# Attention's output projection as seven block products, with x in another basis

## The chip, the cores and the metric

One Trainium2 chip, one of its cores. The metric is the device time of one execution in microseconds, the lower the better.

## The reference

Two layers on 2048 tokens of width 512, in float32: a block-sparse linear map and a routed bias mix (layer 0), then attention and a gated feed-forward (layer 1), each behind a norm and added to x. The change is in attention's last line:

```python
x = x + attention(layernorm(x))
# in attention, 8 sequences of 256 tokens, 32 query heads of 128, 8 key and value heads:
scores = einsum('bhqd,bhkd->bhqk', q, k) * scale      # causal
out = einsum('bhqk,bhkd->bhqd', softmax(scores), v)
return out.reshape(b, s, H * D) @ Wo.T                # 4096 -> 512
```

## The kernel before

Every float32 product is made from parts: an operand is split into a high part (ScalarE, `hi_part`, line 68) and a low part (`lo_part`, line 73, VectorE or GpSimd), and three matmuls (high by high, low by high, high by low; `PASSES`) add up in PSUM.

`attention` (line 1387) runs over 32 units u. A unit is one pair of sequences and one group of four query heads that share a key and value head; b = 0, 1 is the sequence. Two units make a set n of four sequences (n = u // 2); four units make one group of heads g, for which Wq and Wo are loaded anew. Even u are first pairs, odd u second pairs. The order of work on each engine is written out by hand, one list for each engine (`first_pair`, `second_pair`, `last_pair` in `act_program`, `dve_program` and `pe_program`, a loop in `pool_program`); each engine works in that order and semaphores tie them together.

In a unit TensorE makes the scores of four heads for each b (`scores`), VectorE adds the mask and takes the row maximum (`score`), ScalarE the exponentials, VectorE the inverse sums, GpSimd the scaling (`normalize`). TensorE turns the probabilities in three blocks for each b (`flip`), into the PSUM banks of the scores; ScalarE and VectorE split them (`prob_hi`, `prob_lo`). `values` multiplies by V, in two halves of tokens, into `ps_o`; `out_hi` (ScalarE) and `out_lo` (VectorE) split the result. `output` (matmul in line 2039) multiplies by Wo: for each (u, b) two token tiles, each 4 heads x 3 parts of 512 columns, into one bank of `ps_q` each, and `add` (line 1779) adds the bank to x.

Between these runs Q of the next set, already a 2x2 block product with seven products P1 to P7, each in two halves (`product`, line 1977): second pairs run P1, P6, P2, P7 and P4, first pairs P5 and P3. Its weights need sums S1 to S4 of the raw blocks (`QueryWeights.make`, GpSimd, lines 302 to 310), and its token operands come back from DRAM through SP's queue (`TokenOperands.load`). `ps_q` is shared by Q and the outputs, bank by bank. The room of the raw weights serves Wq and Wo in turn, and holds partial results of Q.

At the start of attention the first token operands are stored to DRAM (`store_first`) while ten half products run; the slots of S1 and S4, the keys and the values lie in the room of operands that are used or stored by then.

## Time and profile before

| | us |
|---|---|
| median of 3 runs (1640.36 to 1641.25) | 1640.48 |
| the profiled execution | 1640.91 |
| its span, first to last instruction | 1639.0 |
| TensorE busy | 1611.7 |
| VectorE, ScalarE, GpSimd busy | 1157.3, 893.1, 704.0 |
| one set (two units) in attention | 63.84 |

Times are microseconds from the start of the span. A matmul's recorded length holds its way through the pipeline, so neighbours overlap; what one costs is the distance from its start to the next start. The windows view gives busy time of each engine in a stretch; the chain of waits goes back from the last instruction to whatever released each one; the timeline gives single instructions, with the idle time ahead of each and its releaser in brackets.

### The profile page before, as it was taken

What the parts mean: (1) busy time and instruction counts of PE and PEld (TensorE: products, weight loads), DVE (VectorE), ACT (ScalarE), POOL (GpSimd) and SP (SyncE); (2) the same over time, 40 slices, a digit from 0 to 9 for tenths busy, and PEclk for the clock granted to TensorE, in tenths of its full rate; (3) what the DMA queues carried; (4) which work ended last, traced back from release to release, by engine and by line L of the source; (5) the groups of instructions that cost most, each with busy time, mean ns of one, the idle gap of its engine ahead of it and who ended that gap; (6) DMA issues with size and microseconds to landing.
All of it is one profiled execution on the core that took longest, in us unless ns stands there. A gap on an engine that the chain in (4) does not pass through costs nothing.

```text
span 1639.0 us, 26345 instructions
## 1 busy us (share of the span) xinstructions
PE 1611.7 (98%) x8270; PEld 1358.8 (83%) x8270; DVE 1157.3 (71%) x3012; ACT 893.1 (54%) x2424; POOL 704.0 (43%) x1147
## 2 busy tenths in 40 slices
PE   8999998999999999999999999999998999999999
PEld 7887876888888888888888888888887888888887
DVE  7985655677676676776676667667667688778676
ACT  4887555466556555555655655556546543435432
POOL 6862014154144234324414424325316397718752
PEclk9999999999999999999999999999999999999999
DMA  5014665825425434444354255245320111103111
GB/s 174 20 34 153 240 243 209 293 87 193 167 82 179 168 117 167 144 153 168 114 182 168 79 191 169 91 172 170 122 91 26 58 53 65 40 24 99 65 65 52
DMA packets 117305, 208.31 MB, mean 127 GB/s; under 512 B 8688, under 2 KB 28144, under 8 KB 115120
## 3 DMA queue, kind: packets, MB, share of 16 engines
q1 hardware_dynamic: 117168, 206.64, 36.9%
q8 instruction: 68, 1.11, 0.3%
q14 instruction: 69, 0.57, 0.1%
HBM read 170.95 MB, written 35.65 MB: 126 GB/s over the span
## 4 chain that ended last, share of the span: by engine, by line
PE 90%; DVE 4%; ACT 2%; issue 1%; DMA 1%; POOL 1%; SPq 0%; DVEq 0%; ACTq 0%; POOLq 0%
PE ps_q L2039 21%; PE ps_q L1977 18%; PE f_ps_r L2526 11%; PE ps_o L2019 8%; PE f_ps_y L2550 7%; PE ps_s L1995 5%; PE ps_s L2007 5%; PE ps_s L1993 3%; PE kv_banks L1362 2%; PE kv_banks L855 2%; PE kv_banks L1346 2%; PE f_ps_r L2510 1%; PE kv_banks L1353 1%; PE kv_banks L1078 1%; PE kv_banks L1071 1%
## 5 line engine op out<-in xcount | busy, mean ns | idle before, releaser
L2039 PE MATMUL ps_q<-kv_w_hi,o_hi 128*128 128x512 f32 x512 | 202.1, 395 | 0.7 <-issue 0.7
L2039 PE MATMUL ps_q<-kv_w_lo,o_hi 128*128 128x512 f32 x512 | 199.7, 390 | 0.0
L2039 PE MATMUL ps_q<-kv_w_hi,o_lo 128*128 128x512 f32 x512 | 199.6, 390 | 0.0
L73 POOL TENSOR_TENSOR h_lo<-v_raw,h_hi 128x512 fp32r<-128x512 f32 x32 | 41.4, 1293 | 339.8 <-ACT h_hi L68 339.8
L1578 ACT ACTIVATE prob<-prob,neg_max 128x128 f32<-128x128 f32 x256 | 100.3, 392 | 151.0 <-DVE neg_max L1749 151.0
L1521 POOL TENSOR_SCALAR prob<-prob,inv_sum 128x128 f32<-128x128 f32 x256 | 95.3, 372 | 176.4 <-DVE inv_sum L1754 176.4
L1779 DVE TENSOR_TENSOR x<-ps_q,x 128x512 f32<-128x512 f32 x128 | 88.1, 689 | 111.8 <-PE ps_q L2039 111.8
L68 ACT ACTIVATE o_hi<-ps_o 128x512 fp32r<-128x512 f32 x128 | 76.3, 596 | 142.6 <-PE ps_o L2019 142.6
L73 DVE TENSOR_TENSOR o_lo<-ps_o,o_hi 128x512 fp32r<-128x512 f32 x128 | 88.2, 689 | 69.3 <-ACT o_hi L68 69.2
L1977 PE MATMUL ps_q<-h_hi,kv_w_hi 128*128 128x512 f32 x320 | 127.8, 399 | 0.0
L1580 ACT ACTIVATE prob<-prob,neg_max 128x256 f32<-128x256 f32 x256 | 126.8, 496 | 0.0
L1977 PE MATMUL ps_q<-h_lo,kv_w_hi 128*128 128x512 f32 x320 | 125.2, 391 | 0.0
L1977 PE MATMUL ps_q<-h_hi,kv_w_lo 128*128 128x512 f32 x320 | 125.1, 391 | 0.0
L1522 POOL TENSOR_SCALAR prob<-prob,inv_sum 128x256 f32<-128x256 f32 x256 | 122.6, 479 | 0.0
L2039 PEld LDWEIGHTS ps_q<-kv_w_lo,o_hi 128*128 128x128 f32 x512 | 96.1, 188 | 20.2
L2039 PEld LDWEIGHTS ps_q<-kv_w_hi,o_hi 128*128 128x128 f32 x512 | 96.2, 188 | 19.5 <-issue 0.9
L2039 PEld LDWEIGHTS ps_q<-kv_w_hi,o_lo 128*128 128x128 f32 x512 | 96.2, 188 | 18.7
L2007 PEld LDWEIGHTS ps_s<-ident,prob 128*128 128x128 f32 x768 | 92.0, 141 | 21.0 <-POOL prob L1522 3.1
L2526 PE MATMUL f_ps_r<-h_hi,kv_w_hi 128*128 128x512 f32 x280 | 109.1, 390 | 0.0
L2007 PE MATMUL ps_s<-ident,prob 128*128 128x128 f32 x768 | 105.8, 274 | 3.2 <-POOL prob L1522 2.5
L2526 PE MATMUL f_ps_r<-h_lo,kv_w_hi 128*128 128x512 f32 x280 | 108.9, 389 | 0.0
L2526 PE MATMUL f_ps_r<-h_hi,kv_w_lo 128*128 128x512 f32 x280 | 108.9, 389 | 0.0
(255 smaller groups left out, 4769.7 us busy)
## 6 DMA issues: line engine op xcount, KB each, us to landing
h_hi<-operand_scratch SPq DMA_DIRECT2D x105, 512.0 KB, 4.2
...
```

The source lines that it names most:

```text
L73: return dve.tensor_tensor(parts[LO], src, parts[HI].bitcast(F32), ALU.subtract)
L1521: pool.tensor_scalar(prob[:, b, h, 0:P], prob[:, b, h, 0:P], inv_sum[:, b, h, 0:1], 1.0, ALU.mult, ALU.mult)
L1522: pool.tensor_scalar(prob[:, b, h, P:3 * P], prob[:, b, h, P:3 * P], inv_sum[:, b, h, 1:2], 1.0, ALU.mult, ALU.mult).then_inc(normed, 1)
L1578: act.activation(prob[:, b, h, 0:P], prob[:, b, h, 0:P], ACT.Exp, scale=-1.0, bias=neg_max[:, b, h, 0:1], accum_out=row_sum[:, b, h, 0:1])
L1580: act.activation(prob[:, b, h, P:3 * P], prob[:, b, h, P:3 * P], ACT.Exp, scale=-1.0, bias=neg_max[:, b, h, 1:2], accum_out=row_sum[:, b, ...
L1779: dve.tensor_tensor(x[:, t, :], ps_q[:, half, :], x[:, t, :], ALU.add).then_inc(y_read, 1)
L1977: done = pe.matmul(ps_q[:, i, :], left[s][:, c, i * HEAD:(i + 1) * HEAD], right[t][:, c, :], start=(c == 0 and m == 0), stop=(c == 1 and m ...
L2007: done = pe.transpose(ps_t[:, (b + blk) % 2, h * P:(h + 1) * P], prob[:, b, h, blk * P:(blk + 1) * P], ident[:, :])
L2019: done = pe.matmul(ps_o[:, half, :], v[i][:, 2 * b + tile, :], prob_t[j][blk], start=(n == 0 and m == 0), stop=(n == len(blocks) - 1 and m ...
L2039: done = pe.matmul(ps_q[:, half, :], o[b][i][:, half, h, :], wo[j][:, h, :], start=(h == 0 and m == 0), stop=(h == GROUP - 1 and m == 2))
L2526: last = pe.matmul(bank(kind, k, name), stationary[a], feed.operand(right)[b][:, c, :], start=(c == 0 and m == 0), stop=(c == 1 and m == 2))
L2550: last = pe.matmul(ps_y[:, t % 4, :], inner[m, n][a][:, t % 4 * P:(t % 4 + 1) * P], down[m][b], start=(m == 0 and i == 0), stop=(m == chun ...
```

## The change

The output projection of a pair (u, b) becomes a 2x2 block product: rows are the two token tiles, the inner dimension is two halves of two heads, the columns two halves of 256. Seven products of 2 heads x 3 parts x 256 columns are made (`OUT_ORDER`). Their left factors are A11, A12 and A22 of the attention's result and its sums S1, S2, S4 and D, made for each pair by VectorE (`out_second`) and GpSimd (`out_early`, `out_sum`), split by ScalarE and GpSimd; the raw sums lie in `prob`. The right factors are B11, B21, B22 of Wo and T1 to T4, made once for a group by GpSimd (`OutputWeights.make`, `make_last`). x is held with its outer quarters changed (`change_basis`), so that products are added to it without further sums; VectorE adds in four pieces (`take`). At the end GpSimd changes x back (`make_plain`), and the feed-forward's first adds wait for it.

The second b's outputs now run in the next unit, between its two sets of scores. V and K, and the slots of S1, T2, T4 and T1, get other rooms; the block B22 is stored with the first ones.

```diff
-        self.slots += [[w[:, c:c + 1, 0:PAIR].rearrange("p a (k n) -> p (a k) n", k=2) for w in h3] for c in (0, 2)]
+        self.slots += [[w[:, c:c + 1, at:at + PAIR].rearrange("p a (k n) -> p (a k) n", k=2) for w in h3] for c, at in ((0, PAIR), (2, 0))]
...
-        elif name == "S1":
-            act.wait_ge(self.q_done, self.products("P1", 1, 0))
-            operands.await_first_stored(act)
         elif name == "S4":
...
+OUT_ORDER = ("P5", "P1", "P7", "P2", "P4", "P6", "P3")
+OUT_FACTORS = {"P1": ("A11", "B11"), "P7": ("D", "T3"), "P5": ("S1", "T1"), "P2": ("A12", "B21"), "P6": ("S2", "T2"), "P3": ("S4", "B22"), "P4": ("A22", "T4")}
+OUT_GIVEN, OUT_MADE = ("B11", "B21", "B22"), ("T1", "T3", "T2", "T4")
+    SLOT = {"B11": 0, "B21": 1, "B22": 2, "T3": 3, "T1": 4, "T2": 5, "T4": 6}
...
+        flat = [[w[:, at_wo + n * HID:at_wo + (n + 1) * HID] for w in whole] for n in range(4)]
+        flat += [[w[:, c:c + 1, at:at + PAIR].rearrange("p a n -> p (a n)") for w in h3] for c, at in ((1, 0), (3, 0), (2, PAIR))]
...
+    def hi(self, act, name, g):
+        if name in OUT_GIVEN:
+            act.wait_ge(self.query.raw_loaded, 32 * g + 32)
+        else:
+            act.wait_ge(self.made, 8 * g + OUT_MADE.index(name) + 1)
...
+        hi_part(act, [w[:, :, :] for w in self.operand(name)], self.block(name)).then_inc(self.hi_done, 1)
+    def given_lo(self, dve, name, g):
+        dve.wait_ge(self.hi_done, self.hi_count(name, g))
+        lo_part(dve, [w[:, :, :] for w in self.operand(name)], self.block(name)).then_inc(self.lo_done, 1)
+    def make(self, pool, g):
+        n = 8 * g
+        pool.wait_ge(self.lo_done, 3 * g + 1)
+        pool.tensor_tensor(self.block("T1"), self.block("B12"), self.block("B11"), ALU.subtract).then_inc(self.made, 1)
+        pool.wait_ge(self.made, n + 1)
+        pool.tensor_tensor(self.block("T3"), self.block("B12"), self.block("B22"), ALU.subtract).then_inc(self.made, 1)
...
-        eng.wait_ge(self.step_stored[0], 32 * 4 + 32 * 2)
+        eng.wait_ge(self.step_stored[0], 32 * 4 + 32 * 3)
...
-        v = [w.rearrange("p (t d) -> p t d", t=4) for w in operands.spare(0)]
-        k = [w.rearrange("p (b n) -> p b n", b=2) for w in operands.spare(1)]
+        v = [w.rearrange("p (t d) -> p t d", t=4) for w in operands.spare(0, 0)]
+        k = [w.rearrange("p (b n) -> p b n", b=2) for w in operands.spare(1, 1)]
...
+        o_raw = [prob[:, b, :, :].rearrange("p h n -> p (h n)").rearrange("p (m n) -> p m n", n=QUARTER) for b in range(2)]
+        ps_y = ps_q[:, :, :].rearrange("p a n -> p (a n)").rearrange("p (m n) -> p m n", m=4)
+        pairs = x[:, :, :].rearrange("p t f -> p (t f)").rearrange("p (t m n) -> p t m n", m=4, n=QUARTER)
...
+        REGION = {"P5": 0, "P4": 0, "P1": 1, "P6": 1, "P2": 2, "P7": 3, "P3": 3}
...
-            operands.store_first(sp, ("B11", "B21"), operands.step_stored[0])
+            operands.store_first(sp, ("B11", "B21", "B22"), operands.step_stored[0])
...
+            def change_basis(j):
+                outer = pairs[:, j, 0:4:3, :]
+                pool.tensor_tensor(outer, pairs[:, j, 1:2, :].to_broadcast([P, 2, QUARTER]), outer, ALU.subtract).then_inc(plain, 1)
...
+            def out_early(u, b):
+                w = 2 * u + b
+                pool.wait_ge(o_hi, 5 * w + 1)
+                pool.tensor_tensor(o_raw[b][:, 1, :], o_raw[b][:, 2, :], o_raw[b][:, 3, :], ALU.add).then_inc(o_sum, 1)
+                pool.wait_ge(o_hi, 5 * w + 2)
+                lo_part(pool, [part[:, b, :, :].rearrange("p h n -> p (h n)") for part in o_last], o_raw[b][:, 3, :]).then_inc(o_sum, 1)
+            def out_sum(u, b):
+                pool.wait_ge(o_lo, 2 * (2 * u + b) + 1)
+                pool.wait_ge(o_sum, 5 * (2 * u + b) + 2)
+                pool.tensor_tensor(o_raw[b][:, 3:5, :], o_raw[b][:, 3:5, :], o_raw[b][:, 0:1, :].to_broadcast([P, 2, QUARTER]), ALU.add).then_inc(o_sum, 1)
+            def out_made_lo(u, b, half):
+                pool.wait_ge(o_hi, 5 * (2 * u + b) + 4 + half)
+                lo_part(pool, [part[:, 2 * half:2 * half + 2, :, :].rearrange("p m h n -> p m (h n)") for part in o_made],
+                        o_raw[b][:, 3 * half:3 * half + 2, :]).then_inc(o_sum, 1)
+            def out_parts(u, b):
+                out_early(u, b)
+                out_sum(u, b)
+                out_made_lo(u, b, 0)
+                out_made_lo(u, b, 1)
...
+            for j in range(TILES // 2):
+                change_basis(j)
             weights.made_lo_part(pool, "S1", 0)
...
-                if q == 0 and n + 1 == SETS:
+                    if u == 0:
+                        normalize(u, 1)
+                    outputs.make(pool, g)
+                    outputs.make_last(pool, g)
+                    if u:
+                        normalize(u, 1)
+                    outputs.made_lo(pool, "T1", g)
+                    out_early(u, 0)
+                    outputs.made_lo(pool, "T3", g)
+                    out_sum(u, 0)
+                    out_made_lo(u, 0, 0)
+                    outputs.made_lo(pool, "T2", g)
+                    out_made_lo(u, 0, 1)
+                    outputs.made_lo(pool, "T4", g)
+                elif q == 0 and n + 1 < SETS:
+                    weights.make_sums(pool, g + 1)
+                    normalize(u, 1)
+                    weights.made_lo_part(pool, "S2", g + 1)
+                    out_parts(u, 0)
+                    weights.made_lo_part(pool, "S3", g + 1)
...
+                    feed_tiles(0, 3)
+                    out_parts(u, 0)
+                    feed_tiles(3, 4)
...
+            def out_first_hi(u, b):
+                w = 2 * u + b
+                act.wait_ge(pv_done, 2 * w + 1)
+                act.activation(o_raw[b][:, 2:4, :], ps_o[:, 0, :].rearrange("p (m n) -> p m n", m=2), ACT.Copy).then_inc(o_hi, 1)
...
+            def out_made_hi(u, b, half):
+                w = 2 * u + b
+                act.wait_ge(o_sum, 5 * w + (3 if half else 1))
...
+                if n % 2 and n + 1 < SETS:
+                    for name in GIVEN:
+                        weights.given_hi_part(act, name, g + 1)
...
+                for h in range(GROUP):
+                    exponentials(u, 1, h)
...
+                    elif n + 1 < SETS:
+                        weights.made_hi_part(act, "S2", g + 1, operands)
+                        weights.made_hi_part(act, "S3", g + 1, operands)
+                    prob_hi(u, 0, 0)
+                    prob_hi(u, 0, 1)
                 query_hi("C22", 0, n)
                 query_hi("C22", 1, n)
+                prob_hi(u, 0, 2)
...
+            def out_second(u, b):
+                w = 2 * u + b
+                dve.wait_ge(pv_done, 2 * w + 2)
+                dve.wait_ge(o_hi, 5 * w + 1)
+                other = ps_o[:, 1, :].rearrange("p (m n) -> p m n", m=2)
+                dve.tensor_tensor(o_raw[b][:, 0:5:4, :], o_raw[b][:, 2:4, :], other, ALU.subtract).then_inc(o_lo, 1)
+            def take(u, b, n):
+                w = 2 * u + b
+                tile = pairs[:, 4 * (u // 2 % 2) + 2 * (u % 2) + b, :, :]
+                done, src, dst = ((2, ps_y[:, 0:2, :], tile[:, 1:3, :]), (4, ps_y[:, 3, :], tile[:, 1, :]),
+                                  (6, ps_y[:, 0:2, :], tile[:, 0:2, :]), (7, ps_y[:, 2:4, :], tile[:, 2:4, :]))[n]
+                dve.wait_ge(y_done, 7 * w + done)
...
+            def scores_and_takes(u):
+                for h in range(GROUP):
+                    score(u, 0, h)
+                take(u - 1, 1, 0)
+                inverse(u, 0, 0)
+                inverse(u, 0, 1)
+                take(u - 1, 1, 1)
+                inverse(u, 0, 2)
+                inverse(u, 0, 3)
+                take(u - 1, 1, 2)
+                take(u - 1, 1, 3)
...
+                    scores_and_takes(u)
+                    if n % 2 and n + 1 < SETS:
+                        for name in GIVEN:
+                            weights.given_lo_part(dve, name, g + 1)
+                    if n % 2 == 0:
+                        outputs.given_lo(dve, "B11", g)
+                        outputs.given_lo(dve, "B21", g)
+                        outputs.given_lo(dve, "B22", g)
                     for h in range(GROUP):
                         score(u, 1, h)
+                    total("C22", 0, n)
                     total("U4", 0, n)
-                    inverse(u, 1, 0)
-                    inverse(u, 1, 1)
                     total("C22", 1, n)
-                    inverse(u, 1, 2)
...
+            def out_product(u, b, name):
+                w, g = 2 * u + b, u // 4
+                bank = REGION[name] // 2
+                if name in ("P5", "P7"):
+                    if w:
+                        pe.wait_ge(y_read, 4 * w - 1 + bank)
+                    if b == 0 and u < UNITS - 1:
+                        pe.wait_ge(q_summed, summed("C21", bank, u // 2 + 1) if u % 2 else summed("C12", bank, u // 2))
+                if name in ("P4", "P6"):
+                    pe.wait_ge(y_read, 4 * w + 1)
...
+                for h in range(2):
                     for m, (i, j) in enumerate(PASSES):
-                        done = pe.matmul(ps_q[:, half, :], o[b][i][:, half, h, :], wo[j][:, h, :],
-                                         start=(h == 0 and m == 0), stop=(h == GROUP - 1 and m == 2))
+                        begins = name in ("P5", "P7") and h == 0 and m == 0
+                        done = pe.matmul(ps_y[:, REGION[name], :], tokens[i][:, h, :], block[j][:, h, :], start=begins,
...
             def second_half(u):
                 flip(u, 1, 0)
                 flip(u, 1, 1)
-                output(u, 0, 0)
+                output(u, 0, OUT_ORDER[:1])
                 flip(u, 1, 2)
                 values(u, 1, 0)
-                output(u, 0, 1)
+                output(u, 0, OUT_ORDER[1:4])
                 values(u, 1, 1)
+                output(u, 0, OUT_ORDER[4:])
             def first_pair(u, n):
                 if u:
                     scores(u, 0)
-                    output(u - 1, 1, 1)
-                    pe.wait_ge(y_read, 4 * u - 1)
+                    output(u - 1, 1)
+                    scores(u, 1)
+                    pe.wait_ge(y_read, 8 * u - 1)
                     product("P5", 0, n)
-                    scores(u, 1)
-                    pe.wait_ge(y_read, 4 * u)
+                    pe.wait_ge(y_read, 8 * u)
                 else:
...
-                product("P3", 1, n)
                 values(u, 0, 0)
                 values(u, 0, 1)
+                product("P3", 1, n)
                 second_half(u)
...
             def second_pair(u, n):
                 scores(u, 0)
-                pe.wait_ge(y_read, 4 * u - 1)
+                output(u - 1, 1)
+                scores(u, 1)
+                pe.wait_ge(y_read, 8 * u - 1)
                 product("P1", 0, n + 1)
-                pe.wait_ge(y_read, 4 * u)
+                pe.wait_ge(y_read, 8 * u)
                 product("P1", 1, n + 1)
-                scores(u, 1)
...
+                if k == 1:
+                    dve.wait_ge(attended.plain, TILES)
```

## Rows read from the trace of the kernel before

**Rows 1.** The page: busy time by engine; the chain by engine, by line.

```profile
PE 1611.7 (98%) x8270; PEld 1358.8 (83%) x8270; DVE 1157.3 (71%) x3012; ACT 893.1 (54%) x2424; POOL 704.0 (43%) x1147
...
PE 90%; DVE 4%; ACT 2%; issue 1%; DMA 1%; POOL 1%; SPq 0%; DVEq 0%; ACTq 0%; POOLq 0%
...
PE ps_q L2039 21%; PE ps_q L1977 18%; PE f_ps_r L2526 11%; PE ps_o L2019 8%; PE f_ps_y L2550 7%; PE ps_s L1995 5%; PE ps_s L2007 5%; PE ps_s L1993 3%; PE kv_banks L1362 2%; PE kv_banks L855 2%; PE kv_banks L1346 2%; PE f_ps_r L2510 1%; PE kv_banks L1353 1%; PE kv_banks L1078 1%; PE kv_banks L1071 1%
```

**Rows 2.** Windows of one set: stretch, length, busy time of each engine, clock, DMA.

```profile
410.27:474.11 63.84, 63.84 (x346) 54.75 (x345) 42.80 (x133) 33.70 (x107) 15.48 (x34) 1.00 0.43 147
```

**Rows 3.** The chain in order of time, units 4 and 5: start, length, what.

```profile
401.82 1.38 PE ps_q L1977 x6
...
405.45 0.44 PE ps_s L2007 x4
...
407.36 2.04 PE ps_o L2019 x9
...
418.25 5.44 PE ps_q L2039 x24
...
424.26 0.22 PE ps_s L1993 x2
...
424.49 0.36 PE ps_s L1995 x3
```

**Rows 4.** Timeline, a head's weight loads: start, length, engine, line.

```profile
806.77 0.19 PEld L1995 LDWEIGHTS ps_s<-h_hi,kv_w_lo 128*128 128x128 f32 x1
...
806.89 0.19 PEld L1995 LDWEIGHTS ps_s<-h_lo,kv_w_hi 128*128 128x128 f32 x1
```

**Rows 5.** Groups by line and form: count, busy us, mean ns, idle before.

```profile
L73 POOL TENSOR_TENSOR kv_w_lo<-w_raw,kv_w_hi 128x512 fp32r<-128x512 f32 x48 | 61.0, 1295 | 0.0
...
L73 POOL TENSOR_TENSOR kv_w_lo<-f_gate_raw,kv_w_hi 128x256 fp32r<-128x256 f32 x70 | 50.5, 740 | 15.2 <-ACT kv_w_hi L68 15.2
...
L73 DVE TENSOR_TENSOR kv_w_lo<-w_raw,kv_w_hi 128x512 fp32r<-128x512 f32 x24 | 20.9, 870 | 4.1 <-ACT kv_w_hi L68 4.1
```

**Rows 6.** Line L73 on VectorE by tiles: ns min/median/max, starts, forms.

```profile
L73 DVE TENSOR_TENSOR kv_w_lo<-q_part,kv_w_hi x64: 408/416/1080, 282.1 to 1246.9; 128x256 fp32r<-128x256 f32 x64
```

**Rows 7.** Timeline, unit 4: values' second half begins; ScalarE, VectorE follow the first.

```profile
407.87 0.39 PE L2019 MATMUL ps_o<-prob_t_hi,h_hi 128*128 128x512 f32 x1
...
408.07 0.60 ACT L68 ACTIVATE o_hi<-ps_o 128x512 fp32r<-128x512 f32 x1 [0.74 <-PE ps_o L2019]
...
408.70 0.69 DVE L73 TENSOR_TENSOR o_lo<-ps_o,o_hi 128x512 fp32r<-128x512 f32 x1 [0.57 <-ACT o_hi L68]
```

**Rows 8.** Timeline, units 4 and 5: scores on VectorE, exponentials, normalization.

```profile
396.45 0.37 POOL L1521 TENSOR_SCALAR prob<-prob,inv_sum 128x128 f32<-128x128 f32 x1 [3.56 <-DVE inv_sum L1754]
...
397.25 0.37 POOL L1521 TENSOR_SCALAR prob<-prob,inv_sum 128x128 f32<-128x128 f32 x1
...
424.44 0.29 DVE L1747 CUSTOM_DVE_ANT_0 prob<-ps_s,causal 128x128 f32<-128x128 f32 x1
...
425.00 0.08 DVE L1749 DVE_READ_ACCUMULATOR2_ANT neg_max<- 128x1 f32 x1
...
425.12 0.40 ACT L1578 ACTIVATE prob<-prob,neg_max 128x128 f32<-128x128 f32 x1 [5.72 <-DVE neg_max L1749]
...
426.01 0.39 ACT L1578 ACTIVATE prob<-prob,neg_max 128x128 f32<-128x128 f32 x1
```

**Rows 9.** Timeline, the start of attention: two waits.

```profile
257.54 0.63 ACT L68 ACTIVATE h_hi<-w_raw 128x512 fp32r<-128x512 f32 x1 [10.41 <-DMA operand_scratch<-h_lo]
...
261.23 0.55 PE L1993 MATMUL ps_s<-k_raw,q_first 128*128 128x128 f32 x1 [6.58 <-DVE h_lo L73]
```

**Rows 10.** Windows of the last unit, 31.

```profile
1256.00:1290.00 34.00, 28.71 (x154) 23.76 (x153) 25.69 (x78) 18.38 (x52) 14.70 (x28) 0.95 0.16 55
```

**Rows 11.** Timeline, unit 2: a sum on GpSimd and a low part on VectorE.

```profile
352.87 1.29 POOL L302 TENSOR_TENSOR w_raw<-w_raw 128x512 f32<-128x512 f32 x1 [10.04 <-DVE kv_w_lo L73]
...
353.70 1.01 DVE L73 TENSOR_TENSOR kv_w_lo<-w_raw,kv_w_hi 128x512 fp32r<-128x512 f32 x1
```

463 lines of the change are left out of this document (260 added, 203 removed).

## The prediction, made before the change was run

> **What bounds the kernel now.** First the page's busy line and the chain of waits by line: TensorE is busy for 98% of the span, and 90% of the chain that ended last is TensorE's own work, the output projection (L2039) first with 21% [rows 1]. Then the windows: in attention one set of two units takes 63.84 us, and TensorE is busy for all 63.84; VectorE has 42.8, ScalarE 33.7, GpSimd 15.5 [rows 2]. So in these 16 sets nothing but TensorE's own columns counts, and every microsecond by which another engine comes late will be new. The chain of waits in order of time gives the price of each step on TensorE [rows 3]: a projection of one pair (u, b) 5.44 (24 matmuls of 512 columns), a half product of Q 1.38, a turn of four blocks 0.44, the values of one b 2.04 (a third of it the first half), the three 256-column matmuls of a head 0.36 and its two small ones 0.22; four heads 2.31.
>
> **What it removes.** 24 matmuls of 512 columns become 7 x 6 = 42 of 256. No run of 42 is in the trace; the nearest rows are the heads' 256-column matmuls: three take 0.36 [rows 3], and their weight loads, 0.19 long, start 0.12 apart, so loads overlap [rows 4]. I take 0.115, between a third of 0.36 and half of a 512-column step (5.44 / 48 = 0.113): 42 x 0.115 = 4.83 against 5.44, 0.61 less, times 64 pairs = 39 us. Ends: 0.12 a matmul leaves 0.4 a pair, 26 us; 0.113 gives 0.68, 43 us.
>
> **What it adds, in busy time.** Per pair: GpSimd gets one sum and one low part of 256 (0.74 each) and three operations of 512 (1.29 each), 5.4 us; VectorE one more operation of 512 and one of 256 (0.69, 0.42); ScalarE 1.6 us more (0.60 per 512). Per group of four units GpSimd has four sums and four low parts for the seven weight blocks (8 x 1.29) in place of four low parts, and VectorE three low parts [rows 5 to 7]. GpSimd's busy time in a first pair with these sums (u = 4, 8, ...) becomes 1.3 + 8 x 0.80 + 8 x 1.29 + 2 x 5.4 = 28.8 [rows 5, 8]; TensorE's work in that unit is only 4.62 (scores) + 4.83 + 4 x 1.38 + 6 x 0.44 + 4.08 + 4.83 = 26.5. So the cover for anything late is gone there, and the order in the queues decides. I follow it from t = 0, the first score of a unit.
>
> *Wait 1, the third turn of a first pair.* TensorE now runs the scores (2.31), all seven products of the pair before (to 7.14), the second scores, two half products P5, two turns, one P3, and wants the third turn at 7.14 + 2.31 + 2.76 + 0.88 + 1.38 = 14.5. That turn writes where the first one's result lies, so it needs the first low part of the probabilities. VectorE's queue has the last take of the old pair (7.14 + 0.2 + 0.69 = 8.0), then three low parts of weights (0.87 each on average, 2.4: 10.4), only then the second scores (first result 0.64 later, 11.0); ScalarE takes four exponentials at 0.89 (14.6), two high parts of weight sums that now stand before the probabilities (15.7), the high part (0.60), and VectorE the low part (0.69): 17.0. TensorE waits 2.5 (1.9 if the three low parts run at 0.61). Queued behind that take on VectorE are both b's scores and totals, so nothing overtakes it [rows 5, 7, 8]. In the kernel before, the second scores follow one take and one total, and this turn never waits.
>
> *Wait 2, the values of b = 0.* P3's second half, which stood between the third turn and the values, now stands behind them. The third probability block needs 0.2 + 0.60 + 0.69 after its turn, and behind ScalarE's and VectorE's queries (four copies, two low parts, a total) some 0.6 more; TensorE has 1.36 of other work: 0.7, from 0.15 to 0.9 [rows 7].
>
> *Wait 3, the first output product P5 in a first pair.* It needs S1's low part. From the end of the values: 0.2 to reach VectorE, the difference 0.69, GpSimd's out_sum 1.29, then its low part 1.29: 3.5. TensorE has P3 (1.38) and two turns (0.88) meanwhile: 1.3 of waiting. In units 4, 8, ... the low parts of T1 and T3 stand ahead in GpSimd's queue, which comes from a full stretch: one more operation, 2.5. In second pairs both halves of P4 lie there too (3.6): nothing [rows 3, 5, 7].
>
> *Wait 4, the third turn of b = 1, every unit.* Between it and the first turn stood half a projection (2.72); now P5 alone, 0.69, and a turn 0.44, while the first block's parts take 0.2 + 0.60 + 0.69: 0.4.
>
> *Wait 5, second pairs.* The copy of P1 follows the exponentials, which follow the takes: P6's second half waits some 0.35 (0 to 0.5).
>
> Four units: odd-set first pair 2.5 + 0.7 + 1.3 + 0.4 = 4.9; even-set 6.1; two second pairs 1.5; 12.5 lost against 8 x 0.61 = 4.9 saved, **+7.6**. Units 2 to 29 are seven such groups: +53.
>
> *The start.* ScalarE waited 10.4 us for stores before S1's high part, the keys' behind it, and TensorE stood 6.58 [rows 9]. S1's slot and the keys now lie where nothing is stored, so this goes. But S4's slot still waits for the stores, now three blocks (two more DMAs; bound: one more to three more microseconds), with the exponentials and the C21 queries behind it; eight changes of basis (8 x 1.29 = 10.3) stand in GpSimd's queue ahead of S1's low part, hidden while TensorE has its ten first half products; and in unit 0 GpSimd makes four sums and two low parts (7.7) ahead of S1 of the outputs, some 5 of which TensorE sees. B22's two stores also move in SP's queue from behind the first load of Wo to ahead of it; that load waits for S4's low part anyway. I take 0, from -6 to +6.
>
> *Edits at no cost.* The load of Wq now waits for T4's low part in place of Wo's, made two units before that load is due: hidden by those units, and if not, one load late in each of seven groups. The zeroed semaphore joins two others and costs nothing.
>
> *The end.* In the last unit the turns of the feed-forward's tokens move from Q's banks to those of the scores, and ahead of the outputs only four of eight are left. In unit 30 three tiles of the last norm stand in GpSimd's queue ahead of the output sums (the norm's apply alone is a pass over 512 columns). TensorE already idles 5.3 of 34 us in unit 31 [rows 10]. I take +4, from 0 to +10. The return of x to its plain basis (8 x 1.29 in all) lies on GpSimd beside the feed-forward's first group; it costs nothing while VectorE's first add there comes after it, up to 5 us if not.
>
> The sum against the profiled execution (1640.9 us, 0.4 above the median of the three runs): 1640.9 + 53 + 0 + 4 = **1698**.
>
> **A behaviour that the sum leaves out.** VectorE's low part of weights has taken 1.01 us beside a GpSimd sum, instead of 0.69 for one out of PSUM, and one 256-column low part out of SBUF 1.08 instead of 0.42 [rows 6, 11]. The Trainium skill says ("SBUF — State Buffer", section "SBUF: two separate sides") that a VectorE operation with two SBUF inputs and a GpSimd operation exclude each other for a whole instruction; the trace's stretched rows agree.
>
> **The rivals.** (a) GpSimd blocks VectorE. In the new kernel GpSimd is busy most of the time, and the low parts of Q that stand ahead of the probabilities (C22, C12, C21) read SBUF twice. If one in each unit loses 0.66 (1.08 - 0.42) on the path and the weights' low parts 0.3 each, that is 4 x 0.66 + 6 x 0.3 = 4.4 per four units less what already waits: about +2, 14 us in all, 1712. For it: the stretched rows; against it: they are few in the kernel before. (b) Not slower: the queues leave room, because takes and low parts run in gaps that my chain sees as filled, and only waits that follow from two operations alone remain: wait 3 at 1.3 in 16 first pairs, wait 4 at 0.4 in 32 units, 34 us against 39. With the start's gain of 5 that is 1631. It decides where waits 1, 2 and 5 together stay under about 1 us per four units. Against it: wait 1 alone is a plain queue of 9.9 us behind the end of the products. (c) The weight load sets the step: 0.19 a load [rows 4] times 42 = 8.0 a pair, +2.5 x 64 = +163, 1800. Against it: the heads' loads do start 0.12 apart. (d) The change does not do what it says: the start's stall only moves behind S4. That is inside the -6 to +6.
>
> **How the numbers follow.** Forecast 1680 to 1706: 0.55. Rival (a), 1706 to 1730: 0.24. Rival (b): 0.11, most of it faster. Rival (c): 0.02. Between (b) and the forecast, 1645 to 1680: 0.08. The low end takes wait 1 at 1.9, wait 2 at 0.15, wait 3 at 1.3 everywhere, no wait 5, 43 saved: 8.3 - 5.4 = 2.9 a group, +20, less 6 at the start: 1655. The high end: 26 saved (3.3 a group), all waits and (a): 12.5 + 2 - 3.3 = 11.2, +78, and 10 at the end: 1729. Range 1655 to 1730. What a measurement of this kernel can tell from no change is about 0.2%; faster than that 0.09, within 0.03, slower 0.88.
>
> **What would show it.** The windows of one set: 63.84 becomes about 67.6, with TensorE no longer busy throughout; GpSimd's busy time above 40. The waits list: TensorE's turns waiting for the probabilities' low parts, P5 on o_made's low part from GpSimd. The 256-column matmuls of the outputs 0.115 apart. I am wrong if a set comes under 63, if the turns of first pairs do not wait, or if the new matmuls step by more than 0.12.

## The result, and the profile after

The changed kernel takes **1777.67 us** (1775.25 to 1778.94, four runs) against 1640.42 for the one before: ratio 1.0833, 95% interval 1.0816 to 1.085. It is 137 us slower; the forecast was 1698, 58 slower, with a range up to 1730. The direction was right, the size was not.

Where the 137 us lie, from the starts of the same matmuls in both traces: up to the first score of unit 2 the new kernel loses 7.5 us (336.7 against 329.2); units 2 to 29 take 1004.2 instead of 893.7, 110.5 more, 15.8 for each group of four units; from unit 30 to the feed-forward 87.0 instead of 67.8, 19.2 more; the feed-forward takes as long as before.

The page after, its busy line and the chain by engine (against [rows 1]; PE is TensorE, PEld its weight loads, DVE VectorE, ACT ScalarE, POOL GpSimd):

```profile
PE 1635.5 (92%) x9422; PEld 1411.5 (79%) x9422; DVE 1278.0 (72%) x3164; ACT 996.6 (56%) x2640; POOL 1118.6 (63%) x1515
...
PE 72%; DVE 13%; ACT 7%; POOL 5%; issue 3%; DMA 0%; SPq 0%; DVEq 0%; ACTq 0%; POOLq 0%
```

TensorE is busy 24 us longer than before, though it has fewer columns to do (more on its clock below), but its share of the chain fell from 90% to 72%: VectorE, ScalarE and GpSimd now set a quarter of the span. The windows of units 4, 5, 6 and 7, a unit each, begun some 5 us ahead of its first score (as in [rows 2]: stretch, length, busy time of PE, PEld, DVE, ACT and POOL, granted clock, DMA share, GB/s):

```profile
403.50:439.20 35.70, 29.88 (x193) 26.38 (x192) 25.90 (x73) 22.89 (x67) 29.80 (x36) 0.95 0.31 104
439.20:476.30 37.10, 35.70 (x228) 31.78 (x227) 25.06 (x72) 20.31 (x60) 18.04 (x28) 1.00 0.46 157
476.30:509.50 33.20, 28.48 (x193) 24.95 (x192) 26.16 (x73) 21.62 (x65) 27.19 (x34) 1.00 0.33 111
509.50:546.60 37.10, 35.73 (x229) 31.80 (x228) 25.05 (x72) 21.52 (x64) 20.74 (x30) 1.00 0.47 158
```

Two sets take 143.1 us where [rows 2] gives 127.7. First pairs lose most: TensorE idles 5.8 us in unit 4 and 4.7 in unit 6, and in unit 4 GpSimd is as busy as TensorE. TensorE's waits, summed by cause (us in total, times, longest):

```profile
PE ps_s L2208 <- DVE prob_t_lo L73: 42.1, 39, 2.7
PE ps_q L2259 <- POOL o_made_lo L73: 36.6, 15, 6.9
PE ps_o L2224 <- DVE kv_w_lo L73: 11.3, 16, 1.9
PE ps_q L2178 <- DVE q_part L1946: 8.9, 14, 0.6
PE ps_q L2259 <- DVE x L1977: 7.8, 2, 4.3
PE ps_s L2208 <- DVE neg_max L1933: 6.6, 14, 0.5
```

The first line is the turns (waits 1 and 4 of the forecast), the second the outputs' P5 (wait 3), the third the values (wait 2). One place of each in the timeline (start, length, what, idle before and its releaser), and the 42 matmuls from the chain in order of time (against [rows 3]); units 4 and 5:

```profile
410.85 5.03 PE ps_q L2259 x42
...
421.40 1.12 PE L2208 MATMUL ps_s<-ident,prob 128*128 128x128 f32 x8 [0.47 <-DVE neg_max L1933]
423.16 0.47 PE L2178 MATMUL ps_q<-h_hi 128*128 128x512 f32 x1 [0.63 <-DVE q_part L1946]
426.10 0.66 PE L2208 MATMUL ps_s<-ident,prob 128*128 128x128 f32 x4 [1.31 <-DVE prob_t_lo L73]
428.78 0.50 PE L2224 MATMUL ps_o<-kv_w_hi,h_hi 128*128 128x512 f32 x1 [0.64 <-DVE kv_w_lo L73]
434.79 0.36 PE L2259 MATMUL ps_q<-h_hi,o_made_hi 128*128 128x256 f32 x1 [2.76 <-POOL o_made_lo L73]
...
474.19 0.66 PE L2208 MATMUL ps_s<-ident,prob 128*128 128x128 f32 x4 [1.11 <-DVE prob_t_lo L73]
```

42 matmuls take 5.03 us, 0.12 each. A pair's 42 matmuls of 256 columns are 0.41 us cheaper than the 24 of 512 were (5.44), 26 us in all. In start-to-start distances, less what the same matmuls take without a wait, wait 1 is 3.05 us, wait 2 1.05, wait 3 2.93 in even sets and 1.62 in odd ones, wait 4 1.33 in second pairs. What holds the turn at 474.19, from the same timeline, VectorE and GpSimd:

```profile
470.70 2.54 POOL L73 TENSOR_TENSOR o_made_lo<-prob,o_made_hi 128x512 fp32r<-128x512 f32 x2
...
472.12 1.41 DVE L73 TENSOR_TENSOR kv_w_lo<-w_raw,kv_w_hi 128x256 fp32r<-128x256 f32 x1
```

A query's low part of 256 columns takes 1.41 us and ends 0.3 us behind the second of GpSimd's two operations; it takes 0.41 alone (at 474.65). And after the 2.76 us wait at 434.79 the same steps got longer: a turn took 0.71 instead of 0.41, half of the values 1.43 instead of 0.68. The window there shows the clock:

```profile
434.80:442.00 7.20, 7.20 (x39) 6.65 (x40) 4.15 (x7) 2.56 (x6) 5.06 (x5) 0.76 0.11 42
```

That is between the two levels that the clock has, 1.2 GHz (0.50) and 2.4 GHz (1.00). In the start and the end it is low as well: 0.83 from 250 to 300 us, where the kernel before has 0.93, 0.88 in unit 30 and 0.93 from there to the feed-forward, where the kernel before has 1.00 and 0.96.

The start: GpSimd's changes of basis, VectorE's low parts beside them, and the stall that was 6.58 in [rows 9]:

```profile
247.24 10.80 POOL L1607 TENSOR_TENSOR x<-x 128x512 f32<-128x512 f32 x8
...
252.38 2.86 DVE L73 TENSOR_TENSOR kv_w_lo<-w_raw,kv_w_hi 128x256 fp32r<-128x256 f32 x2
...
255.17 1.74 DVE L73 TENSOR_TENSOR h_lo<-k_raw,h_hi 128x512 fp32r<-128x512 f32 x1
...
257.16 0.46 PE L2194 MATMUL ps_s<-k_raw,q_first 128*128 128x128 f32 x2 [2.71 <-DVE h_lo L73]
```

And the three longest waits of the end (against [rows 10]), in the first score and takes of unit 30, in its outputs, and in the last outputs:

```profile
1349.54 0.39 PE L2259 MATMUL ps_q<-h_hi 128*128 128x256 f32 x1 [3.45 <-DVE x L1977]
...
1373.38 0.55 PE L2259 MATMUL ps_q<-h_hi,o_made_hi 128*128 128x256 f32 x1 [6.94 <-POOL o_made_lo L73]
...
1424.38 0.39 PE L2259 MATMUL ps_q<-h_hi 128*128 128x256 f32 x1 [4.32 <-DVE x L1977]
```

### The profile page after: what moved, and what is told of

Its sections match the earlier page's. It is cut to its first block, busy times and chain, and to the rows that moved or that the text cites. A ratio compares the mean times of both kernels' runs of the same rounds, so it can differ in the third digit from the quotient of the medians.

```text
span 1776.5 us, 30088 instructions
## 1 busy us (share of the span) xinstructions
PE 1635.5 (92%) x9422; PEld 1411.5 (79%) x9422; DVE 1278.0 (72%) x3164; ACT 996.6 (56%) x2640; POOL 1118.6 (63%) x1515
## 3 DMA queue, kind: packets, MB, share of 16 engines
q1 hardware_dynamic: 117168, 206.64, 34.2%
## 4 chain that ended last, share of the span: by engine, by line
PE 72%; DVE 13%; ACT 7%; POOL 5%; issue 3%; DMA 0%; SPq 0%; DVEq 0%; ACTq 0%; POOLq 0%
PE ps_q L2259 17%; PE ps_q L2178 11%; PE f_ps_r L2752 10%; PE f_ps_y L2776 7%; PE ps_o L2224 6%; DVE kv_w_lo L73 4%; PE ps_s L2196 4%; PE ps_s L2194 3%; PE ps_s L2208 2%; PE kv_banks L1443 2%; PE kv_banks L937 2%; ACT prob L1729 2%; ACT prob L1727 2%; PE kv_banks L1427 2%; DVE prob_t_lo L73 1%
## 5 line engine op out<-in xcount | busy, mean ns | idle before, releaser
L1977 DVE TENSOR_TENSOR x<-ps_q,x 128x512 f32<-128x512 f32 (+1 forms) x256 | 159.6, 624 | 99.1 <-PE ps_q L2259 91.0
L73 POOL TENSOR_TENSOR o_made_lo<-prob,o_made_hi 128x512 fp32r<-128x512 f32 x128 | 166.7, 1321 | 0.3 <-ACT o_made_hi L68 0.3
L2208 PE MATMUL ps_s<-ident,prob 128*128 128x128 f32 x768 | 113.4, 286 | 48.7 <-DVE prob_t_lo L73 42.1
L1630 POOL TENSOR_TENSOR prob<-prob 128x512 f32<-128x512 f32 x64 | 82.6, 1290 | 97.8 <-DVE prob L1962 96.5
L1623 POOL TENSOR_TENSOR prob<-prob 128x256 f32<-128x256 f32 x64 | 47.2, 738 | 146.9 <-ACT prob L1757 146.9
L68 ACT ACTIVATE o_given_hi<-ps_o 128x512 fp32r<-128x512 f32 x64 | 38.3, 599 | 158.9 <-DVE prob L1962 158.9
L2259 PE MATMUL ps_q<-h_hi,o_made_hi 128*128 128x256 f32 x256 | 76.4, 298 | 40.4 <-POOL o_made_lo L73 36.6
L73 DVE TENSOR_TENSOR prob_t_lo<-ps_s,prob_t_hi 128x512 fp32r<-128x512 f32 x128 | 83.6, 683 | 38.3 <-ACT prob_t_hi L68 38.3
L1933 DVE CUSTOM_DVE_ANT_0 prob<-ps_s,causal 128x256 f32<-128x256 f32 x256 | 107.0, 418 | 0.0
L73 POOL TENSOR_TENSOR kv_w_lo<-f_up_raw,kv_w_hi 128x256 fp32r<-128x256 f32 x71 | 57.7, 830 | 71.8 <-ACT kv_w_hi L68 71.8
L2194 PE MATMUL ps_s<-k_raw,q_first 128*128 128x128 f32 x512 | 98.9, 274 | 3.2 <-DVE h_lo L73 2.7
```

The source lines that it names most:

```text
L73: return dve.tensor_tensor(parts[LO], src, parts[HI].bitcast(F32), ALU.subtract)
L1933: dve.tensor_tensor_reduce(out=prob[:, b, h, P:3 * P], in0=ps_s[:, h, 2 * P:4 * P], in1=causal[:, :], scale=-SCALE, scalar=3.0e38, op0=ALU ...
L1977: dve.tensor_tensor(dst, src, dst, ALU.add).then_inc(y_read, 1)
L2194: pe.matmul(ps_s[:, h, 0:P], q_first[:, h, b, :], k_raw[:, b, 0:P], start=True, stop=True)
L2208: done = pe.transpose(ps_t[:, (b + blk) % 2, h * P:(h + 1) * P], prob[:, b, h, blk * P:(blk + 1) * P], ident[:, :])
L2259: done = pe.matmul(ps_y[:, REGION[name], :], tokens[i][:, h, :], block[j][:, h, :], start=begins, stop=(h == 1 and m == 2), skip_group_che ...
```

## The experiments

The theory after the result: the waits follow from the order in the queues, as forecast, but each is longer, because VectorE's low parts with two SBUF operands are held up while GpSimd runs, and because the clock falls behind some waits. Rivals: plain queue order; the 256-column matmuls themselves; one engine's total work, so that a wait taken away comes back elsewhere. Each run has an expectation of its own with a theory and a rival; "theory" or "rival" behind a time says which of the two it fell to.

### GpSimd writes, but reads nothing

```diff
-lo_part(pool, [part[:, 2 * half:2 * half + 2, :, :]... for part in o_made], o_raw[b][:, 3 * half:3 * half + 2, :])
+outputs.blank(pool, o_made[LO][:, 2 * half:2 * half + 2, :, :]...)
...
+    def blank(self, pool, out):
+        pool.memset(out, 0.0).then_inc(self.link, 1)
+        self.links += 1
+        pool.wait_ge(self.link, self.links)
+        return pool.memset(out, 0.0)
```

> The changed kernel, in which GpSimd's operations for the outputs (sums, low parts, weight sums T1 to T4) are each replaced by two fills with zero of the same room: about as long, in the same places of the queue and behind the same waits, but reading nothing from SBUF; the products of sums are therefore wrong. Theory (VectorE's low parts with two SBUF inputs are held up by GpSimd's reading operations): the 256-column low parts go back from a mean of 0.70 to 0.41 us, those of Wo's blocks from 1.04 to 0.61, the third turn of b = 1 in second pairs waits 0.4 instead of 1.3, the third turn of even-set first pairs 2.0 instead of 3.0; 1740 to 1760 us if a pair of fills lasts 1.2 us, less if it is shorter. Rival (order in the queues alone): a low part's length is not what TensorE waits for; with fills of the same length nothing moves, 1770 to 1780.

Measured 1738.05 us, 40 less: theory. The groups by form of VectorE's 256-column low parts (count, busy us, mean ns), the changed kernel first:

```profile
L73 DVE TENSOR_TENSOR kv_w_lo<-w_raw,kv_w_hi 128x256 fp32r<-128x256 f32 x64 | 44.5, 697 | 0.3
L73 DVE TENSOR_TENSOR kv_w_lo<-q_part,kv_w_hi 128x256 fp32r<-128x256 f32 x64 | 43.5, 680 | 0.0
```

and with fills:

```profile
L73 DVE TENSOR_TENSOR kv_w_lo<-w_raw,kv_w_hi 128x256 fp32r<-128x256 f32 x64 | 28.9, 453 | 0.6 <-ACT kv_w_hi L68 0.3
L73 DVE TENSOR_TENSOR kv_w_lo<-q_part,kv_w_hi 128x256 fp32r<-128x256 f32 x64 | 33.8, 528 | 0.0
```

The place in a second pair that answers to 472.12 above, in the timeline of this run:

```profile
459.81 0.43 DVE L73 TENSOR_TENSOR kv_w_lo<-w_raw,kv_w_hi 128x256 fp32r<-128x256 f32 x1
459.91 0.53 POOL L345 MEMSET o_made_lo<- 128x512 f32 x1
...
461.05 0.66 PE L2215 MATMUL ps_s<-ident,prob 128*128 128x128 f32 x4 [0.40 <-DVE prob_t_lo L73]
```

Beside a fill, the low part runs its 0.43 us, and the idle time before the turn falls from 1.11 to 0.40 (the wait start to start from 1.33 to 0.64, where the forecast had counted 0.4 for wait 4). The Trainium skill ("SBUF — State Buffer", section "SBUF: two separate sides") says that the lock between a VectorE operation with two SBUF inputs and GpSimd counts only against a GpSimd operation that reads SBUF; the two rows, 1.41 and 0.43, agree. The three low parts of Wo's blocks in unit 4, first the changed kernel, then with fills:

```profile
416.61 2.98 DVE L73 TENSOR_TENSOR kv_w_lo<-w_raw,kv_w_hi 128x512 fp32r<-128x512 f32 x3
```

```profile
407.65 1.89 DVE L73 TENSOR_TENSOR kv_w_lo<-w_raw,kv_w_hi 128x512 fp32r<-128x512 f32 x3
```

The third turn of that unit comes 1.1 us earlier. Odd-set first pairs stayed at 33.0: there GpSimd still read (its weight sums for Wq), and the three low parts of Wq's blocks kept their 2.98. Not all of the 40 us is the lock: a pair of fills lasts 1.05 us (0.53 each), 0.24 less than the 1.29 of what they replace, in three of seven even sets the clock did not fall (32.2 us instead of 33.75), and 6.4 of the 40 lie ahead of unit 2, where these causes are not separated.

### The probabilities first on VectorE

```diff
-                query_lo("C21", 0, n + 1)
                 prob_lo(u, 1, 0)
                 prob_lo(u, 1, 1)
+                query_lo("C21", 0, n + 1)
                 query_lo("C21", 1, n + 1)
```

and the same for C12 in first pairs.

> Only VectorE's order is changed: the low parts of the queries C21 and C12 stand behind the first two low parts of the probabilities of b = 1, not ahead of them. Theory: the third turn of b = 1 in second pairs waits 0.4 instead of 1.3 (15 units, 14 us) and that of first pairs 0 to 0.2 instead of 0.44 (16 units, 4 us): 1757 to 1765. Rival (the low part of the query is only moved, and the next scores or the takes wait for it): 1774 to 1780.

Measured 1759.35, 18.3 less: theory. A second pair went from 37.11 to 36.30, 12 us in 15 of them; most of the rest is even-set first pairs whose clock did not fall (34.2 instead of 35.6, three of seven); first pairs of odd sets gained nothing. With the lock still there, the order alone takes its cost off the path of second pairs (36.30 with fills, too).

### Without the sums

```diff
-                    tokens = [part[:, at, :, :] for part in o_made]
+                    tokens = [part[:, b, at:at + 2, :] for part in o_given]
```

with `out_early`, `out_sum`, `out_made_lo` and `out_made_hi` gone.

> The seven products of an output take their left factors from the given halves of the attention's result alone; the sums on GpSimd, their high parts on ScalarE and their low parts are left out (the outputs are wrong by that). TensorE's 42 matmuls a pair, the takes, Wo's seven blocks and the changes of basis stay. Theory (the wait for GpSimd's low part, 36.6 us in all, the lower clock behind it, some 13, and most of the lock on VectorE, some 20, come from these operations): 1690 to 1715. Rival (columns and weight loads of the 256-column matmuls set the time): over 1755. Either way the 42 matmuls stay 0.12 apart.

Measured 1732.39: between the two, and a miss for the theory. The 42 matmuls stayed at 5.03. Even-set first pairs fell from 35.6 to 32.97, their clock now at 1.00, and second pairs from 37.1 to 36.3; the first pairs of odd sets took 32.97 instead of 33.14, nothing gained. The changed kernel in unit 6:

```profile
506.17 0.36 PE L2259 MATMUL ps_q<-h_hi,o_made_hi 128*128 128x256 f32 x1 [1.45 <-POOL o_made_lo L73]
507.33 0.66 PE L2208 MATMUL ps_s<-ident,prob 128*128 128x128 f32 x4 [0.21 <-DVE prob_t_lo L73]
```

and the same turn of unit 6 without sums:

```profile
499.98 0.66 PE L2192 MATMUL ps_s<-ident,prob 128*128 128x128 f32 x4 [1.53 <-DVE prob_t_lo L73]
```

P5 no longer waits for GpSimd, and the turn behind it waits 1.53 for VectorE instead of 0.21. Two late queues stood behind one another; the waits list names only the first. TensorE's total for the turns rose from 42.1 to 53.7.

### One place in GpSimd's queue at the end

```diff
-                    feed_tiles(0, 3)
                     out_parts(u, 0)
-                    feed_tiles(3, 4)
+                    feed_tiles(0, 4)
```

> Only GpSimd's order in unit 30 is changed: the sums of the outputs stand ahead of four tiles of the last norm instead of behind three. Theory: TensorE's wait of 6.9 us for the low part there shrinks to the 1.5 of the other odd sets; 1770 to 1773. Rival (the feed-forward's turns wait for the norm's tiles instead): 1775 to 1779.

Measured 1777.91, no change: rival. The 6.94 became 2.21, and the wait came back at the next outputs, behind the tiles that had moved (timeline of units 30 and 31):

```profile
1368.08 0.36 PE L2258 MATMUL ps_q<-h_hi,o_made_hi 128*128 128x256 f32 x1 [2.21 <-POOL o_made_lo L73]
...
1383.00 0.36 PE L2258 MATMUL ps_q<-h_hi,o_made_hi 128*128 128x256 f32 x1 [2.78 <-POOL o_made_lo L73]
```

### All of the end's order

```diff
-                if n + 2 == SETS:
-                    final_statistics(0, 4)
...
+                if u == UNITS - 2:
+                    final_statistics(0, 2)
                 take(u - 1, 1, 2)
                 take(u - 1, 1, 3)
+                if u == UNITS - 2:
+                    final_statistics(2, 4)
...
-                feed.sums(dve, 0, 1)
                 take(u, 1, 0)
-                feed.sums(dve, 0, 2)
                 take(u, 1, 1)
```

and GpSimd's last five tiles spread over unit 31, around the normalizations.

> Only the order in units 30 and 31 is changed: GpSimd makes the outputs' sums ahead of the last norm's tiles and normalizes ahead of the last two tiles; VectorE's four statistics stand between and behind the takes of unit 29 instead of ahead of unit 30's scores; its last four takes stand ahead of the feed-forward's sums. Theory (the 3.5, 6.9 and 4.3 us waits there are the places of single operations in the queues, and with all moved nothing takes over): 1764 to 1769. Rival (as with the sums alone, each wait comes back behind the next one): 1775 to 1779.

Measured 1766.26, 11.4 less: theory. The waits of 3.45 and 4.32 are gone, the 6.94 is 2.19; a turn of unit 31 now waits 3.48 for VectorE. By the traces the stretch from unit 30 to the feed-forward is 10.4 us shorter. So about half of the end's 19.2 us were the places of a few operations in two queues. The one move in GpSimd's queue alone had given nothing; VectorE's moves were not run alone.

### The changes of basis later

```diff
-            for j in range(TILES // 2):
-                change_basis(j)
             weights.made_lo_part(pool, "S1", 0)
+            pool.wait_ge(k_lo, 1)
+            for j in range(TILES // 2):
+                change_basis(j)
             weights.made_lo_part(pool, "S4", 0)
```

> Only GpSimd's order at the start is changed: the low part of S1 first, then a wait for the first keys' low part on VectorE, then the eight changes of basis, then S4's low part. Theory (the changes of basis hold up VectorE's low parts of the first queries and keys, 2.86 us for two of 256 columns and 1.74 for the keys): those go back to 0.4 each and 0.6, and TensorE's 2.7 us wait for the keys at 257 goes; S4 and the rest of unit 0 are no later than now; 1774 to 1776. Rival (the time comes back at the next wait of unit 0, since Wo's loads and S4 hang on GpSimd): 1777 to 1779, with the waits at 265 to 290 longer by what the first is shorter.

Measured 1775.53 (1774.72 to 1777.01), 2.1 less. That is in the theory's range but not beyond the scatter: the times overlap those of the changed kernel, and four traces with the same order at the start (the changed kernel, end_order, end_all, given_late_odd) reach the first score of unit 2 between 334.9 and 337.5. The rival's mechanism is in the trace. The 2.71 us stall is gone, and a wait of 3.37 us, 0.46 before, comes up one step later, where a query's low part now stands beside the changes:

```profile
263.02 0.49 PE L2195 MATMUL ps_s<-k_raw,q_first 128*128 128x128 f32 x2 [3.37 <-DVE kv_w_lo L73]
```

### Weights' low parts behind the probabilities, odd sets

```diff
-                    if n % 2 and n + 1 < SETS:
-                        for name in GIVEN:
-                            weights.given_lo_part(dve, name, g + 1)
                     for h in range(GROUP):
                         score(u, 1, h)
...
                 prob_lo(u, 0, 2)
+                if n % 2 and n + 1 < SETS:
+                    for name in GIVEN:
+                        weights.given_lo_part(dve, name, g + 1)
```

> First pairs of odd sets only (units 2, 6, ... 26): the three low parts of Wq's blocks on VectorE stand behind the low parts of the probabilities of b = 0 instead of ahead of the second scores; GpSimd's weight sums behind the normalization of b = 1, and ScalarE's two high parts of sums behind the probabilities of b = 1. Even sets are as before and serve as the control. Theory (the three low parts are the queue that makes the third turn late): in odd sets the waits of 0.5, 0.6 and 1.3 around it go and a first pair takes 31 us instead of 33.1; seven such pairs, 1760 to 1765. Rival (the wait moves to the outputs' P5 or to the third turn of b = 1, whose parts now come later): first pairs of odd sets stay at 33 or grow, 1775 to 1785.

Measured 1806.21, 28.5 more: rival, and well beyond the 1785 that it gave. In unit 6 wait 1 is gone but for 0.2 us (P5 pair 2.73, turns 0.79, P3 1.60), so these three low parts and the two high parts are its cause; unit 4, the control, kept its 0.47, 0.64 and 1.31. But GpSimd's sums for Wq, which had run early while GpSimd had nothing else, now stood ahead of the outputs' sums (unit 6, GpSimd and TensorE):

```profile
501.61 1.71 POOL L303 TENSOR_TENSOR w_raw<-w_raw 128x512 f32<-128x512 f32 x1
...
506.32 1.26 POOL L311 TENSOR_TENSOR w_raw<-w_raw 128x512 f32<-128x512 f32 x1
507.54 0.72 POOL L1623 TENSOR_TENSOR prob<-prob 128x256 f32<-128x256 f32 x1
...
511.73 0.55 PE L2259 MATMUL ps_q<-h_hi,o_made_hi 128*128 128x256 f32 x1 [8.29 <-POOL o_made_lo L73]
```

### Edits together

The first kernel, `combined`, has three of the edits: probabilities first, changes of basis later, all of the end's order. The second, `combined_odd`, also has the weights' low parts behind the probabilities in odd sets; there GpSimd does `normalize(u, 1)`, `out_parts(u, 0)` and `make_sums` in this order, and S2 and S3 are split in the next second pair.

> Three edits together, with the whole computation: the probabilities' low parts first, the changes of basis behind S1's low part and the first keys, and the new order in units 30 and 31. Alone they gave 18.3, 2.1 and 11.4 us. Theory (they lie in different units and don't share a wait): 1744 to 1748. Rival (what one gives the other takes back): 1752 or more.

> The combined order, and in first pairs of odd sets VectorE's three low parts of Wq's blocks behind the probabilities, as tried before, but now GpSimd's four weight sums stand behind the outputs' sums of b = 0 and the high and low parts of S2 and S3 in the next second pair. Theory (the 8.3 us wait of that trial was the weight sums ahead of the outputs' sums, and the third turn's wait stays gone): first pairs of odd sets 30 to 31 us instead of 33.1, seven of them; 1728 to 1736. Rival (GpSimd has no room for them anywhere: second pairs wait for S2, or P5 of b = 1 for its sums): second pairs over 36.3, 1745 or more.

Measured 1747.00 (1740.1 to 1751.5) and 1745.94. The three edits add up, theory: 30.7 us against 31.8 from the single ones, within a spread of 26 to 38 over the four runs. The fourth gives nothing beyond its uncertainty, rival: odd first pairs fell only to about 32.5, their P5 now waiting 2.83 for GpSimd, and in the profiled runs even ones went from 34.2 to 35.4. The profiled run of `combined` is its fastest, at 1740.1, so its 34.2 need not hold for the others. The two traces show one more thing, in unit 4, whose order of work is the same in both. The wait of P5 and the window behind it, first combined, then combined_odd:

```profile
429.25 0.36 PE L2264 MATMUL ps_q<-h_hi,o_made_hi 128*128 128x256 f32 x1 [2.61 <-POOL o_made_lo L73]
...
429.30:437.20 7.90, 7.79 (x56) 7.20 (x57) 6.87 (x10) 3.74 (x8) 6.20 (x6) 1.00 0.12 45
```

```profile
429.41 0.44 PE L2259 MATMUL ps_q<-h_hi,o_made_hi 128*128 128x256 f32 x1 [2.61 <-POOL o_made_lo L73]
...
429.40:438.60 9.20, 9.19 (x56) 8.65 (x56) 7.11 (x10) 3.89 (x8) 6.28 (x6) 0.81 0.11 41
```

The same wait, 2.61 us; once the clock stays at 1.00 and the unit takes 34.19, once it is 0.81 and the unit takes 35.43. What decides between them is not shown here.

### No sums, and every queue rearranged

This is the kernel without sums, in which further the given low parts of Wo and Wq stand behind `prob_lo(u, 0, 2)` and `query_lo` behind `prob_lo(u, 1, 1)` on VectorE, `normalize(u, 1)` ahead of the weight sums on GpSimd, and T1, T3, S2 and S3 behind the probabilities on ScalarE.

> As the run without sums (left factors from the given halves alone, which leaves the outputs wrong), and VectorE's low parts of Wo's and Wq's blocks stand behind the low parts of the probabilities of b = 0, the queries' low parts behind those of b = 1, GpSimd's weight sums behind the normalization of b = 1, ScalarE's high parts of sums behind the probabilities. Theory (in the run without sums VectorE's queue had taken GpSimd's place as the bound; with both gone a first pair falls from 33.0 to 28 or 29, where TensorE's own work is 27): 1655 to 1675. Rival (a first pair is bound by something else that both runs share): over 1710.

Measured 1737.25, 4.9 more than without sums alone: rival. Wait 1 is gone everywhere, but P5 in even sets now waits 5.37 us for T1's low part, which hangs on the weights' low parts, and in odd sets 0.87 and 1.53 for VectorE's queue, with the lower clock behind. Within a first pair each late operation that was moved met the next step that needs it.

### Half the columns

```diff
-                        done = pe.matmul(ps_y[:, REGION[name], :], tokens[i][:, h, :], block[j][:, h, :], start=begins,
+                        done = pe.matmul(ps_y[:, REGION[name], 0:HEAD], tokens[i][:, h, :], block[j][:, h, 0:HEAD], start=begins,
```

> The changed kernel with 128 columns in place of 256 in each of the outputs' matmuls (half of each product is left out). It prices the step: 512 columns step by 0.227 and 256 by 0.120, which is 0.107 for 256 columns and 0.013 beside. Theory (columns and a fixed share): the 42 matmuls step by 0.067, 2.8 us a pair. Rival (the weight load, 0.19 long and two at a time, sets the step): 0.095 or more, 4.0 us a pair.

The step, in the timeline:

```profile
412.95 0.27 PE L2259 MATMUL ps_q<-h_lo,o_made_hi 128*128 128x128 f32 x1
413.06 0.27 PE L2259 MATMUL ps_q<-h_hi,o_made_hi 128*128 128x128 f32 x1
...
1088.53 0.41 PE L2259 MATMUL ps_q<-h_hi,o_made_lo 128*128 128x128 f32 x1
1088.74 0.41 PE L2259 MATMUL ps_q<-h_lo,o_made_hi 128*128 128x128 f32 x1
```

42 matmuls take 4.64, 0.1105 each: rival. Half the columns save 8% of the step, so it has a floor of about 0.11 us here, and 256 columns lie just above it. The floor goes with TensorE's clock: the last two rows lie in a stretch at 0.50, and there the step is 0.21, as long as that of 256 columns at this clock in the changed kernel (nine steps from 292.90 to 294.82, 0.213 each). The weight loads start 0.11 apart as well, but whether the load sets the floor, or the matmul with few columns does, is not separated. The Trainium skill ("TensorE: Matmul & The Clock Gate", section "LDWEIGHTS (loading the stationary operand)") gives a load's time in ns as its columns / 1.2, from which 107 ns is estimated for 128 columns. The loads' starts at full clock lie about 4 ns above that; their recorded length, 0.19 us, does not agree. What keeps 256 columns from half the price of 512 is another thing: 2 x 0.120 - 0.227 = 0.013 us of each matmul does not shrink with the columns.

The run as a whole took 1792.61, longer than with all columns, but it is a single run: its mean clock is 0.959 against 0.981, and unit 22 took 37.9 us with this behind a wait of 1.46:

```profile
1084.00:1091.30 7.30, 7.30 (x31) 6.72 (x30) 3.28 (x6) 1.25 (x3) 2.50 (x2) 0.50 0.00 0
```

The whole stretch is at the lower level, 1.2 GHz.

### The kernel before, with the rooms alone

```diff
-for c in (0, 2)]
+for c, at in ((0, PAIR), (2, 0))]
...
-        elif name == "S1":
-            act.wait_ge(self.q_done, self.products("P1", 1, 0))
-            operands.await_first_stored(act)
...
-operands.spare(0)] ... operands.spare(1)]
+operands.spare(0, 0)] ... operands.spare(1, 1)]
```

> The kernel before with one part of the change alone: S1's slot and the first keys lie where nothing is stored, the first values where S1 lay, and S1 waits for no store. Theory: ScalarE's 10.4 us wait for stores ahead of S1 and the keys goes, TensorE's stand of 6.58 us with it, and of it some 2 to 3 come back at S4, which still waits: 1634 to 1637. Rival (the start's wait only moves behind S4): 1640 to 1641.

Measured 1631.76 us, ratio 0.9949 (0.9937 to 0.9962): 8.3 us faster than the kernel before in the runs beside it (1640.08), more than the stall of 6.58 itself. The window that in the kernel before has a clock of 0.89 and 22.96 us of TensorE:

```profile
245.00:275.00 30.00, 28.68 (x152) 23.37 (x151) 20.69 (x66) 20.54 (x64) 16.03 (x25) 1.00 0.70 245
```

With the stall gone the clock stays at 1.00, and the matmuls that followed it slowly are fast as well. The runs of the kernel before fit this: of the nine, one had a mean clock of 0.999 and took 1638.38, 6.6 above 1631.76, about the stall alone; the other eight, at 0.995 to 0.997, took 1639.08 to 1640.78. The wait at the next score is no longer than it was (0.42 against 0.46). (The first values now wait for the stores as well; nothing waited for them.)

## Why the prediction was right or wrong

Of the 80 us that are missing, some 57 lie in the seven groups, 15 at the end and 7.5 at the start. The steps that failed are the clock and the lock, both left out of the sum, and the totals for the end and the start; the price of a matmul and the lengths of four waits were a little small.

**The bound and the direction** were right: attention hung on TensorE's columns, GpSimd lost its room in first pairs, and each wait that the forecast listed is in the trace, held by the engine it named. Two lie elsewhere than named: wait 1 is spread over the first turn (0.47), the next half product (0.63) and the third turn (1.31), and wait 4 is missing from even-set first pairs, where the wait for P5 covers it.

**What it removes** was mis-sized: "I take 0.115". 0.12 was measured, the forecast's own end of 26 us, and the third of 0.36 that [rows 3] had shown. The value that it preferred leaned towards half of a 512-column step, but 0.013 us of each matmul does not shrink with the columns; the floor of 0.11 lies below both and does not decide between them. This is 13 of the 80 us (64 x 0.20).

**Wait 1**, 2.5 forecast, 3.05 measured; the run with the weights' low parts moved shows its cause as told. **Wait 2**, 0.7 against 1.05. **Wait 3**, 2.5 and 1.3 against 2.93 and 1.62. **Wait 5**, 0.35 against 0.5. Each is a little short; together 2.9 us a group.

**Wait 4** failed in second pairs: 0.4 forecast, 1.33 measured. The sum left the lock out, and rival (a) put it at 14 us and gave it a chance of 0.24. It should have been in the sum: [rows 6] had shown a stretch to 1.08, GpSimd's load was forecast to more than double, and the low part of C21 lies directly ahead of the probabilities. Beside fills, which do not lock, the wait is 0.64. The part that the fills take off TensorE's path is 0.8 a second pair and 1.1 at the third turn of even sets, some 19 us in seven groups, above the rival's 14; at the start the low part of the keys beside the changes of basis kept 2.7 us of a stall that was to go.

**The clock was not in the sum at all.** Even-set first pairs lose 1.2 to 1.6 us behind wait 3, and odd ones 1.55 in two cases of seven. That is about 2 us a group, 14 in all. The start and the end lost to it as well: by their clocks, at most 5 and 7 us more than in the kernel before, an estimate from (1 - clock) x length of the stretches given above. What makes the clock fall behind one wait and not behind another is open.

Added up for a group: 7.6 forecast, 1.6 for the step, 2.9 for waits 1, 2, 3 and 5, some 1.5 for wait 4, 2 for the clock: 15.6, against 15.8 measured.

**The start**, 0 forecast within 6 either way, cost 7.5: the first score comes 4.1 us earlier (257.16 against 261.23), unit 0 takes 7.7 longer (42.3 against 34.6), and unit 1, a second pair like any other, 3.9, for which the sum has no term. That the stall goes was right, as the rooms alone show with 8.3 us gained. But the changes of basis, "hidden while TensorE has its ten first half products", were not: they held up VectorE, though with them moved the wait came up one step later. And unit 0 waits 9.0 us in four places (0.91, 2.41, 1.86 and 3.77, the middle two for the values, the last for the outputs' P5), where the forecast had TensorE see "some 5".

**The end**, +4 from 0 to 10, cost 19.2. The forecast priced the idle time of one unit and named the tiles ahead of the sums, but did not follow the statistics ahead of the takes (3.45) or the takes behind the feed-forward's sums (4.32). Moving them, with the tiles, gave back 11.4, 10.4 of it in this stretch.

**Rival (b)**, not slower because gaps absorb the waits, and **rival (c)**, the weight load: (b) is wrong; (c) was wrong as priced (0.19 a load); there is a floor, at 0.11, and 256 columns stand above it. The line "I am wrong if the new matmuls step by more than 0.12" was drawn just where the measurement fell.
